# Two exp buffers and four product buffers in place of six shared ones, with the order of the heads, decays and state work rewritten in an mLSTM cross-attention and MX-FFN kernel

## The chip, the cores and the metric

One core of a Trainium2 chip runs the whole kernel. The metric is device time in microseconds (us) for one execution, as the median of several. The engines are called PE (TensorE, matmul), PEld (its weight loads), DVE (VectorE), ACT (ScalarE), POOL (GpSimd) and SP (SyncE, which here only issues DMAs). Each engine runs its own instructions strictly in program order, and they meet only at semaphores.

## The reference, cut to what matters

```python
B, S, E, NH, DH = 8, 256, 512, 16, 32              # batches, rows, width, heads, head width
x = x + mlstm(layernorm(x), ctx, ctx)              # q from x, k and v from ctx
x = x + ffn(layernorm(x))                          # MX-quantized gate, up and down products

def mlstm(q, k, v):                                # gates ig, fg: [q, k, v] @ Wi + bi, @ Wf + bf
    log_D = tril(cumsum of log_sigmoid(fg)) + ig   # 256x256 for each head
    D = exp(log_D - rowmax)
    C = (q_h @ k_h.T) / sqrt(DH) * D
    h = C / (max(|C.sum|, exp(-rowmax)) + EPS) @ v_h
    return head_layernorm(h) * ln_scale
```

## The kernel before, in words

**Stages.** First a stage of layer norm, transposes and gate products for the eight batches (to about 109 us). Then the attention stage, one step for each batch b (about 109 to 359 us). Last the FFN over 16 row tiles (from 359.5 us on). The change touches only the attention stage and the few instructions just ahead of it.

**One attention step.** A batch has 256 rows, that is two chunks of 128, and 16 heads, which are worked on in groups of four. So a step has eight numbers n: 0 to 3 are the four groups of chunk 0, 4 to 7 those of chunk 1. For each n:

- `decay(b, n)` on PE (L1242 and L1244) writes the exponent of D into the PSUM tile psB[n % 2]: a product with a mask and then one with the gate rows.
- `exps(b, n)` on ACT (L792) writes exp of it to SBUF, into the tile DC[n % 6].
- `qk(b, c)` on PE (L1230) makes the scores of a whole chunk, four groups at once, in psA.
- `c_mult(b, n)` on DVE (L1013) multiplies the scores by the exp, in place in DC[n % 6].
- `heads(b, n)` on PE (L1253) multiplies the result by the values, into the part of psA that the c_mult has just read.

`DCN = 6` buffers let ACT run ahead of DVE. Tile psB has two buffers, so decay n waits for exp n-2. Chunk 1 also gets a contribution from a carried state: `centre(b, c)` (PE, L1210) makes centred values in psC[0], ACT copies them (`copy_v`, L761), POOL weighs those of chunk 0 (`weigh`, L626), `state` (PE, L1220) makes the state, ACT copies it (`copy_state`, L787), POOL scales the queries (`carry_q`, L636) and `inter` (PE, L1263) adds the product. `copy_h` (ACT, L801) takes each chunk's result out of psA, so that the next `qk` may write there.

**What else each engine does in a step.** The step of batch b also finishes batch b-1 and prepares the FFN's weights. DVE quantizes two weight blocks (`w_front`, `w_round`, `w_back`, `w_pow`: L915 to L946), computes the variance and norm of the heads of b-1 (`head_var`, `head_norm`) and quantizes the normed row block of b-1 (`x1_stats`, `x1_round`). ACT has `round_const` (L714), which needs the `w_pow` of the same block (L933), `head_power` (L780, L781), whose result POOL turns into the scale of `head_norm`, `x1_norm` (L814), `square` (L808) and the copies of the transposed weights (`evac_gate_up`, L719) and rows (`evac_xq`, L820). PE has two `w_transpose` (L1178) and from b = 2 on an `x_transpose` (L1271); both write psC[1], and the second waits until ACT has copied out the first. POOL has `head_rsqrt` (L599 to L603), `residual` (L608, L613), `weigh`, `carry_q`, `x1_rsqrt` and `back_x` (L641).

**The order.** It is written out by hand, in one function `step` for each engine. DVE's is: c_mult 0 to 3, head_var, w_front, w_round, head_norm, w_back, c_mult 4 to 7, w_pow, x1_stats, w_front, w_round, w_back, x1_round, w_pow. ACT's ends with: evac_gate_up, exps 0 and 1 of the next batch, copy_v, exps 2 and 3 of it, square, round_const. PE's ends with decays 0 to 3, qk and centre of the next batch. SP's `turn` issues the loads of the next batch (gate rows, carry rows, context) and of later weights, each behind a wait.

Of the kernel before, what the change touches and what calls it, by code (L numbers as in the profile page):

```python
# [8 lines left out]
ALU = mybir.AluOpType  # L9
# [3 lines left out]
P = 128  # L13
# [9 lines left out]
VW = DH + 1  # L23
SPLIT = 3
DROW = 32
DCN = 6
GK = 2 * NH
UN = 1024
UB = UN // MXB
# [81 lines left out]
def bass_mlstm_cross_attention__mx_ffn_kernel(nc, x, ctx_in, wi, bi, wf, bf, ln_scale, w_gate, w_up, w_down,  # L111
# [11 lines left out]
    with ExitStack() as st:  # L123
        def sb(name, shape, dt=F32):
            return st.enter_context(nc.sbuf_tensor(name, shape, dt))
# [54 lines left out]
        Sst = [sb(f"Sst{p}", [P, HC, VW]) for p in range(2)]  # L180
        vp = [sb(f"vp{p}", [P, NCH, NH, VW]) for p in range(2)]
        vw = sb("vw", [P, NH, VW])
        DC = [sb(f"DC{n}", [P, HC * P]) for n in range(DCN)]
        hf = [sb(f"hf{p}", [P, NCH, NH, VW]) for p in range(2)]

        wgt = vw[:, :, :].rearrange("p h d -> p (h d)")[:, 0:3 * HC * GK].rearrange("p (c k) -> p c k", k=GK)
        ones = qs[0][:, 0:NCH, :].rearrange("p a t -> p (a t)")
        gn = qs[1][:, :, :].rearrange("p (a c) t -> p a c t", a=2)
        ig, ab = (DC[0][:, k * S:(k + 1) * S] for k in range(2))
        mn, f2 = (DC[1][:, k * S:(k + 1) * S] for k in range(2))  # L190
        ga, gmx = (DC[2][:, k * S:(k + 1) * S] for k in range(2))
        ng = DC[3][:, 0:S]
        fc, nms, e2, wj, g5 = mn, ab, ig, f2, ab[:, 0:P]
        spl = hf[0][:, :, :, :].rearrange("p c h d -> p (c h d)")[:, 0:SPLIT * S].bitcast(BF16) \
            .rearrange("p (s t) -> p s t", t=S)
# [148 lines left out]
        def settle(eng):  # L344
            eng.sem_inc(waits_carried, 1)
# [37 lines left out]
        def _(sp):  # L383
# [49 lines left out]
            def load_ctc(b):  # L433
                sp.dma_start(ctc[:, :], ctx_v[b][:, 0, :]).then_inc(ctc_ld, 16)
# [4 lines left out]
            def load_decay(b, p):  # L439
                rows = bass.ts(b, NH)  # L440
                for c in range(NCH):
                    r = DROW * (2 * p + c)
                    t = slice(c * P, (c + 1) * P)
                    sp.dma_start(movt[r:r + SPLIT, :, :].rearrange("s j (i t) -> s (j i) t", t=P),
                                 gs_dram[0:SPLIT, rows, t]).then_inc(d_ld, 16)
                    for s in range(SPLIT):
                        k = r + SPLIT + HC * s
                        sp.dma_start(statt[k:k + HC, :, :],
                                     gs_dram[SPLIT + s, rows, t].rearrange("(j i) t -> i j t", i=HC)).then_inc(d_ld, 16)
# [34 lines left out]
            def turn(b, p, first, weights):  # L484
                sp.wait_ge(d_mm.sem, d_mm.at(b, 1))
                settle(sp)
                load_decay(b + 1, 1 - p)
                sp.wait_ge(qs_ready.sem, qs_ready.at(b, 1))
                settle(sp)
                load_carry(b + 1)  # L490
                sp.wait_ge(state_mm.sem, state_mm.at(b, 1))
                settle(sp)
                load_ctc(b + 1)
                if weights:
                    sp.wait_ge(y_ready.sem, y_ready.unit(2 * b + B + 2))
                    settle(sp)
                    load_gate(b + 2)
                if not first:
                    store_x1(b - 1)
                    load_xr(b)  # L500
                if weights:
                    sp.wait_ge(y_ready.sem, y_ready.unit(2 * b + B + 3))
                    settle(sp)
                    load_up(b + 2)
# [33 lines left out]
        def _(gp):  # L538
# [105 lines left out]
            def step(b, p, n, first, last):  # L644
                if not first:
                    head_rsqrt(b - 1)
                if not first:
                    residual(b - 1)
                if not last:
                    carry_q(b + 1, 1 - p)  # L650
                if not first:
                    x1_rsqrt(b - 1)
                if not last:
                    weigh(b + 1, 1 - p)
                if not first:
                    back_x(b - 1)

# [37 lines left out]
        def _(act):  # L695
# [16 lines left out]
            def round_const(w, p):  # L712
                act.wait_ge(pow_ready.sem, pow_ready.unit(w))
                nc.scalar.activation(wm[:, :], wm[:, :], ACT.Identity, scale=W_SLOPE,  # L714
                                     bias=wbase[:, 0:1]).then_inc(m_ready.sem, 1)
# [46 lines left out]
                                     ACT.Copy).then_inc(vp_ready.sem, 1)  # L762

            copy_v(0, 0, 0)
            round_const(B, 0)
            act.wait_ge(decay_ready, 1)
            nc.scalar.activation(e2, nms, ACT.Exp).then_inc(gexp_ready, 1)
# [20 lines left out]
                                     ACT.Copy, scale=float(DH) ** -0.5).then_inc(state_ev.sem, 1)  # L788

            def exps(b, n):  # L790
                act.wait_ge(d_mm.sem, d_mm.at(b, n + 1))
                nc.scalar.activation(DC[n % DCN][:, :], psB[n % 2][:, :], ACT.Exp).then_inc(d_exp.sem, 1)  # L792

            def copy_h(b, p, c):
                if c == 0 and not (isinstance(b, int) and b < 2):
# [24 lines left out]
                nc.scalar.activation(spent_b[:, b, 0:NCH * E], psC[1][:, :].bitcast(BF16), ACT.Copy).then_inc(xqT_ev.sem, 1)  # L820

            def step(b, p, n, first, last):
                evac_gate_up(2 * b + B, 0, b)
                if not first:
                    head_power(b - 1)
                copy_h(b, p, 0)
                exps(b, 4)
                exps(b, 5)
                copy_v(b, p, 1)
                if not first and not (isinstance(b, int) and b == 1):  # L830
                    evac_xq(b - 2)
                copy_state(b, p)
                exps(b, 6)
                exps(b, 7)
                if not last:
                    round_const(2 * b + B + 2, 0)
                if not first:
                    x1_norm(b - 1)
                copy_h(b, p, 1)
                evac_gate_up(2 * b + B + 1, 1, b)  # L840
                if not last:
                    exps(b + 1, 0)
                    exps(b + 1, 1)
                    copy_v(b + 1, 1 - p, 0)
                    exps(b + 1, 2)
                    exps(b + 1, 3)
                square(b, p)
                if not last:
                    round_const(2 * b + B + 3, 1)

            round_const(B + 1, 1)
            for k in range(HPC):
                exps(0, k)
            pipeline2(ch, act, step)
            head_power(B - 1)

# [40 lines left out]
        def _(ve):  # L897
# [111 lines left out]

            def c_mult(b, n):  # L1010
                ve.wait_ge(qk_done.sem, qk_done.at(b, n + 1))
                ve.wait_ge(d_exp.sem, d_exp.at(b, n + 1))
                nc.vector.scalar_tensor_tensor(out=DC[n % DCN][:, :], in0=psA[:, n % HPC, :], scalar=float(DH) ** -0.5,  # L1013
                                               in1=DC[n % DCN][:, :], op0=ALU.mult, op1=ALU.mult).then_inc(c_ready.sem, 1)

            def head_var(b, p):
                n = hf[p][:, :, :, DH]
# [113 lines left out]
        def _(pe):  # L1131
# [115 lines left out]
            def heads(b, p, n):  # L1247
                c, j = divmod(n, HPC)
                if j == 0:
                    pe.wait_ge(vp_ready.sem, vp_ready.at(b, c + 1))  # L1250
                pe.wait_ge(c_ready.sem, c_ready.at(b, n + 1))
                for i4 in range(HC):
                    last = nc.tensor.matmul(psA[:, j, i4 * VW:(i4 + 1) * VW], DC[n % DCN][:, i4 * P:(i4 + 1) * P],  # L1253
                                            vp[p][:, c, HPC * i4 + j, :], start=i4 == 0, stop=c == 0, skip_group_check=True)
                last.then_inc(h_done.sem, 1)

# [14 lines left out]
                    last = nc.tensor.transpose(dst[:, k * P:(k + 1) * P], xd[:, k * P:(k + 1) * P], identb[:, :])  # L1271
                last.then_inc(xqT_mm.sem, 1)

            def decay_qk(b, p):
                decay(b, p, 0)
                qk(b, 0)
                decay(b, p, 1)

            def step(b, p, n, first, last):
                w_transpose(2 * b + B, 0, rows_order)  # L1280
                for k in range(HPC):
                    heads(b, p, k)
                decay(b, p, 4)
                decay(b, p, 5)
                centre(b, 1)
                qk(b, 1)
                if b >= 2:
                    pe.wait_ge(wT_ev.sem, wT_ev.unit(2 * b + B))
                    x_transpose(b - 2)
                state(b)  # L1290
                decay(b, p, 6)
                decay(b, p, 7)
                for k in range(HPC, 2 * HPC):
                    heads(b, p, k)
                inter(b, p)
                if b >= 2:
                    pe.wait_ge(xqT_ev.sem, xqT_ev.at(b - 2, 1))
                w_transpose(2 * b + B + 1, 1, rows_order)
                if not last:
                    decay_qk(b + 1, 1 - p)  # L1300
                    centre(b + 1, 0)
                    decay(b + 1, 1 - p, 2)
                    decay(b + 1, 1 - p, 3)

            pe.wait_ge(pool_init, 4)
            centre(0, 0)
            pe.wait_ge(gexp_ready, 2)
            for k in range(NCH + 1):
                src = e2[:, k * P:(k + 1) * P] if k < NCH else wj[:, 0:P]
                last = nc.tensor.transpose(psB[1][:, k * P:(k + 1) * P], src, ident[:, :])  # L1310
            last.then_inc(gT_mm, 1)
            pe.wait_ge(tables_ready, 2)
            pe.wait_ge(ls_ready, 1)
            pe.wait_ge(gT_ev, 1)
            decay_qk(0, 0)
            decay(0, 0, 2)
            decay(0, 0, 3)
            for b in range(B):
                step(b, b % 2, b // 2, b == 0, b == B - 1)

# [85 lines left out]
```

## Time and profile before

| what | us |
|---|---|
| median of three runs | 574.56 |
| lowest and highest of them | 566.54, 576.0 |
| the profiled execution's own time | 576.0 |
| its span, first to last instruction | 574.2 |
| PE busy / DVE busy | 500.4 / 457.6 |
| ACT busy / POOL busy | 247.3 / 203.4 |
| mean granted TensorE clock, 1 is full speed | 0.772 |

All rows below are from the one profiled execution. Its own time is 1.8 us above its span, which is what lies outside the first and last instruction. Matmuls are pipelined, so a busy PE is not PE at its peak.

### The profile page before, as it was taken

The page shows a single profiled execution, that of the slowest core. Times are in us where ns is not written, and L with a number is a line of the kernel's source. Part 1 is how long each engine was busy: PE and PEld are TensorE (multiplying, and loading weights), DVE is VectorE, ACT ScalarE, POOL GpSimd, SP SyncE. Part 2 cuts the span into 40 slices and gives each one's busy share as a digit, 9 for nine tenths or more (in the row PEclk, how much of TensorE's full clock was granted, in tenths as well). Part 3 has the DMA queues.
Part 4 walks back from the last instruction along what each step waited for, and adds up shares of the span by engine and source line. Part 5 has one row for each costly group of instructions (what it writes and reads, how often), then busy time and mean ns, then how long its engine had stood idle before and what let it go on. Part 6 is the DMA issues. An engine that isn't in the chain of part 4 may idle for free.

```text
span 574.2 us, 10310 instructions
## 1 busy us (share of the span) xinstructions
PE 500.4 (87%) x3447; PEld 340.8 (59%) x3465; DVE 457.6 (80%) x639; ACT 247.3 (43%) x343; POOL 203.4 (35%) x207
## 2 busy tenths in 40 slices
PE   1597897499989999699998999658999999999984
PEld 1497896288767877476876867224444444444441
DVE  3799996556789798999889785897888888878881
ACT  1466644223544463635354554424434343433341
POOL 3310100100253526353434534534343544344443
PEclk9979856555765667765576666879999999999996
DMA  6566320402050412314050202020111111111210
GB/s 181 196 205 220 119 91 30 133 16 92 23 166 21 129 60 90 99 56 133 1 171 16 92 1 74 1 73 12 56 44 37 37 56 53 37 37 38 72 37 37
DMA packets 30564, 43.70 MB, mean 76 GB/s; under 512 B 6980, under 2 KB 11972, under 8 KB 30532
## 3 DMA queue, kind: packets, MB, share of 16 engines
q1 hardware_dynamic: 30532, 43.26, 23.6%
q8 instruction: 21, 0.34, 0.3%
q14 instruction: 11, 0.09, 0.0%
HBM read 34.41 MB, written 8.85 MB: 75 GB/s over the span
## 4 chain that ended last, share of the span: by engine, by line
PE 63%; DVE 15%; issue 10%; POOL 6%; ACT 4%; DMA 1%; POOLq 1%; SPq 1%; DVEq 0%; ACTq 0%
PE psA L1253 10%; PE psA L1326 9%; PE psA L1335 9%; PE psC L1353 9%; PE psA L1230 4%; PE psC L1210 4%; PE psB L1244 4%; PE psB L1242 4%; PE psB L1345 3%; PE psC L1169 2%; DVE wq L941 2%; DVE wy L938 1%; PE psC L1178 1%; PE psA L1263 1%; DVE stt L953 1%
## 5 line engine op out<-in xcount | busy, mean ns | idle before, releaser
L667 POOL TENSOR_TENSOR kTa<-kTa,ps 128x1024 bf16<-128x1024 bf16 x32 | 61.1, 1911 | 102.7 <-DVE kTa L1112 102.7
L1253 PE MATMUL psA<-vp,DC 128*128 128x33 f32 x512 | 86.4, 340 | 6.3 <-DVE DC L1013 6.2
L1253 PEld LDWEIGHTS psA<-vp,DC 128*128 128x128 f32 x512 | 84.7, 262 | 9.1 <-issue 9.1
L1013 DVE SCALAR_TENSOR_TENSOR DC<-psA,DC 128x512 f32<-128x512 f32 x64 | 41.0, 684 | 31.8 <-PE psA L1230 18.2
L1326 PE MATMUL psA<-WgT,qTa 128*128 128x512 bf16 x247 | 61.4, 392 | 5.4 <-ACT qTa L820 3.3
L1353 PE MATMUL psC<-WdT,kTa 128*128 128x512 bf16 x247 | 61.7, 387 | 2.9 <-ACT kTa L867 2.4
L1335 PE MATMUL psA<-WuT,qTa 128*128 128x512 bf16 x256 | 60.8, 381 | 0.0
L867 ACT ACTIVATE kTa<-psB 128x1024 bf16<-128x1024 bf16 x32 | 32.7, 1023 | 54.6 <-PE psB L1345 54.3
L1100 DVE TENSOR_TENSOR kTa<-kTa,psA 128x1024 f32<-128x1024 f32 x32 | 39.0, 1220 | 18.0 <-PE psA L1335 18.0
L792 ACT ACTIVATE DC<-psB 128x512 f32<-128x512 f32 x64 | 38.1, 597 | 30.3 <-PE psB L1244 30.1
L626 POOL TENSOR_TENSOR vw<-vp,gT 128x528 f32<-128x528 f32 x8 | 10.2, 1279 | 113.5 <-ACT vp L761 69.4
L1353 PEld LDWEIGHTS psC<-WdT,kTa 128*128 128x128 bf16 x256 | 25.2, 99 | 33.4 <-issue 3.1
L1109 DVE TENSOR_TENSOR qTa<-kTa,pinv 128x1024 fp8e4<-128x1024 f32 x32 | 41.1, 1286 | 4.9 <-DVE pinv L921 4.0
L1335 PEld LDWEIGHTS psA<-WuT,qTa 128*128 (+1 forms) x256 | 25.2, 98 | 30.9 <-issue 1.2
L861 ACT ACTIVATE kTa<-psA 128x1024 f32<-128x1024 f32 x32 | 32.7, 1023 | 23.7 <-PE psA L1326 23.7
L1326 PEld LDWEIGHTS psA<-WgT,qTa 128*128 (+1 forms) x256 | 24.4, 101 | 29.4 <-issue 4.7
L714 ACT ACTIVATE wm<-wm,wbase 128x1024 f32<-128x1024 f32 x24 | 27.5, 1146 | 30.6 <-DVE wm L933 30.6
L915 DVE TENSOR_REDUCE pam<-kTa 128x32 f32<-128x1024 f32 x32 | 39.0, 1220 | 1.1
L1242 PE MATMUL psB<-mask,identb 128*128 128x512 bf16 x64 | 35.0, 547 | 5.6 <-DMA statt<-gate_split_scratch 5.6
L1230 PE MATMUL psA<-qTa,kTa 32*128 32x128 f32 x512 | 33.9, 428 | 4.3 <-ACT hf L801 4.3
L608 POOL TENSOR_TENSOR early<-early,lns 128x1024 f32<-128x1024 f32 x8 | 25.2, 3155 | 24.6 <-DVE early L1034 24.6
L1230 PEld LDWEIGHTS psA<-qTa,kTa 32*128 32x128 f32 x512 | 29.5, 318 | 7.5 <-issue 7.5
(131 smaller groups left out, 906.9 us busy)
## 6 DMA issues: line engine op xcount, KB each, us to landing
early<-in_x_dram SPq DMA_DIRECT2D x16, 512.0 KB, 4.1
early<-in_ctx_dram SPq DMA_DIRECT2D x8, 512.0 KB, 4.5
wraw<-in_L_ffn_w_down_dram SPq DMA_DIRECT2D x8, 512.0 KB, 5.1
wraw<-in_L_ffn_w_gate_dram SPq DMA_DIRECT2D x8, 512.0 KB, 3.8
wraw<-in_L_ffn_w_up_dram SPq DMA_DIRECT2D x8, 512.0 KB, 3.5
x_scratch<-early SPq DMA_DIRECT2D x8, 512.0 KB, 3.1
kTa<-x_scratch SPq DMA_DIRECT2D x16, 256.0 KB, 2.7
out_dram<-kTa SPq DMA_DIRECT2D x16, 256.0 KB, 2.0
```

Source lines behind the costliest of these rows:

```text
L667: nc.gpsimd.tensor_tensor(blocks(pd[h]), blocks(pc[h]), spread(ps4[h][:, :], PB), ALU.mult).then_inc(pq_ready.sem, 1)
L792: nc.scalar.activation(DC[n % DCN][:, :], psB[n % 2][:, :], ACT.Exp).then_inc(d_exp.sem, 1)
L915: return nc.vector.tensor_reduce(am, src, AX.X, ALU.max, apply_absolute_value=True)
L1013: nc.vector.scalar_tensor_tensor(out=DC[n % DCN][:, :], in0=psA[:, n % HPC, :], scalar=float(DH) ** -0.5, in1=DC[n % DCN][:, :], op0=ALU.m ...
L1100: nc.vector.tensor_tensor(pr, sg, psA[:, PC:2 * PC, :].rearrange("p a b -> p (a b)"), ALU.mult).then_inc(p_ready.sem, 1)
L1109: fch.link(nc.vector.tensor_tensor(blocks(p8), blocks(pr), spread(pinv[:, :], PB), ALU.mult, saturate=False))
L1230: last = nc.tensor.matmul(psA[:, j, i4 * P:(i4 + 1) * P], kTa[r, b, i4, c * P:(c + 1) * P], qTa[r, b, i4, c * P:(c + 1) * P], start=True, ...
L1242: nc.tensor.matmul(psB[n % 2][:, :].rearrange("p (i t) -> p i t", i=HC), identb[:, :], mask[:, :].unsqueeze(1).broadcast_to([P, HC, P]), s ...
L1253: last = nc.tensor.matmul(psA[:, j, i4 * VW:(i4 + 1) * VW], DC[n % DCN][:, i4 * P:(i4 + 1) * P], vp[p][:, c, HPC * i4 + j, :], start=i4 == ...
L1326: last = nc.tensor.matmul(psA[:, a, :], xqT[q][:, b, c * P:(c + 1) * P], WgT[:, c, h * PW + a * E:h * PW + (a + 1) * E], start=c == 0, sto ...
L1335: last = nc.tensor.matmul(psA[:, PC + a, :], xqT[q][:, b, c * P:(c + 1) * P], WuT[:, c, h * PW + a * E:h * PW + (a + 1) * E], start=c == 0 ...
L1353: last = nc.tensor.matmul(psC[p][:, :], pTs[h][:, k * P:(k + 1) * P], WdT[:, PK * h + k, :], start=h == 0 and k == 0, stop=h == 1 and k == ...
```

## The change

The six in-place buffers DC become two exp buffers `Dt` and four product buffers `CT`. The exp of n goes to Dt[n % 2] and waits until c_mult n-2 is done; c_mult n reads Dt[n % 2], writes CT[n % 4] and waits until heads n-4 is done. The orders of PE, ACT, POOL and SP are rewritten. On PE, decay n+2 now stands behind heads n, only decays 0 and 1 are issued ahead of the step, `qk` of the next batch comes last, both `centre` and `state` of the next batch are made in this step, and the first w_transpose moves behind `qk(b, 1)`. On ACT, exps 0 to 4 stand at the start of the step, behind the `round_const` that ends the step before. The order of DVE's own step is not changed.

```diff
-DCN = 6
-        DC = [sb(f"DC{n}", [P, HC * P]) for n in range(DCN)]
+        Dt = [sb(f"Dt{n}", [P, HC * P]) for n in range(2)]
+        CT = [sb(f"CT{n}", [P, HC * P]) for n in range(HPC)]
...
@@ SP, turn: load_ctc(b + 1) with its wait moves ahead of load_carry(b + 1)
@@ POOL, step
+                    weigh(b + 1, 1 - p)
                     carry_q(b + 1, 1 - p)
                 if not first:
                     x1_rsqrt(b - 1)
-                if not last:
-                    weigh(b + 1, 1 - p)
@@ ACT, ahead of the steps
             copy_v(0, 0, 0)
+            copy_v(0, 0, 1)
@@ ACT
             def exps(b, n):
+                act.wait_ge(c_ready.sem, c_ready.at(b, max(n - 1, 0)))
                 act.wait_ge(d_mm.sem, d_mm.at(b, n + 1))
-                nc.scalar.activation(DC[n % DCN][:, :], psB[n % 2][:, :], ACT.Exp).then_inc(d_exp.sem, 1)
+                nc.scalar.activation(Dt[n % 2][:, :], psB[n % 2][:, :], ACT.Exp).then_inc(d_exp.sem, 1)
...
             def step(b, p, n, first, last):
-                evac_gate_up(2 * b + B, 0, b)
+                exps(b, 0)
+                exps(b, 1)
+                exps(b, 2)
+                exps(b, 3)
+                exps(b, 4)
+                copy_h(b, p, 0)
+                exps(b, 5)
                 if not first:
                     head_power(b - 1)
-                copy_h(b, p, 0)
-                exps(b, 4)
-                exps(b, 5)
-                copy_v(b, p, 1)
+                if not last:
+                    copy_v(b + 1, 1 - p, 0)
+                evac_gate_up(2 * b + B, 0, b)
                 if not first and not (isinstance(b, int) and b == 1):
                     evac_xq(b - 2)
-                copy_state(b, p)
+                if not last:
+                    copy_v(b + 1, 1 - p, 1)
                 exps(b, 6)
                 exps(b, 7)
                 if not last:
                     round_const(2 * b + B + 2, 0)
+                copy_h(b, p, 1)
                 if not first:
                     x1_norm(b - 1)
-                copy_h(b, p, 1)
+                square(b, p)
+                if not last:
+                    copy_state(b + 1, 1 - p)
                 evac_gate_up(2 * b + B + 1, 1, b)
                 if not last:
-                    exps(b + 1, 0)
-                    exps(b + 1, 1)
-                    copy_v(b + 1, 1 - p, 0)
-                    exps(b + 1, 2)
-                    exps(b + 1, 3)
-                square(b, p)
-                if not last:
                     round_const(2 * b + B + 3, 1)
 
+            copy_state(0, 0)
             round_const(B + 1, 1)
-            for k in range(HPC):
-                exps(0, k)
@@ DVE
             def c_mult(b, n):
                 ve.wait_ge(qk_done.sem, qk_done.at(b, n + 1))
+                ve.wait_ge(h_done.sem, h_done.at(b, max(n - HPC + 1, 0)))
                 ve.wait_ge(d_exp.sem, d_exp.at(b, n + 1))
-                nc.vector.scalar_tensor_tensor(out=DC[n % DCN][:, :], in0=psA[:, n % HPC, :], scalar=float(DH) ** -0.5,
-                                               in1=DC[n % DCN][:, :], op0=ALU.mult, op1=ALU.mult).then_inc(c_ready.sem, 1)
+                nc.vector.scalar_tensor_tensor(out=CT[n % HPC][:, :], in0=psA[:, n % HPC, :], scalar=float(DH) ** -0.5,
+                                               in1=Dt[n % 2][:, :], op0=ALU.mult, op1=ALU.mult).then_inc(c_ready.sem, 1)
@@ PE
             def step(b, p, n, first, last):
-                w_transpose(2 * b + B, 0, rows_order)
                 for k in range(HPC):
                     heads(b, p, k)
-                decay(b, p, 4)
-                decay(b, p, 5)
-                centre(b, 1)
+                    decay(b, p, k + 2)
+                if not last:
+                    centre(b + 1, 0)
                 qk(b, 1)
+                w_transpose(2 * b + B, 0, rows_order)
                 if b >= 2:
                     pe.wait_ge(wT_ev.sem, wT_ev.unit(2 * b + B))
                     x_transpose(b - 2)
-                state(b)
+                if not last:
+                    centre(b + 1, 1)
+                heads(b, p, 4)
                 decay(b, p, 6)
+                heads(b, p, 5)
                 decay(b, p, 7)
-                for k in range(HPC, 2 * HPC):
-                    heads(b, p, k)
+                heads(b, p, 6)
+                heads(b, p, 7)
                 inter(b, p)
+                if not last:
+                    state(b + 1)
                 if b >= 2:
                     pe.wait_ge(xqT_ev.sem, xqT_ev.at(b - 2, 1))
                 w_transpose(2 * b + B + 1, 1, rows_order)
                 if not last:
-                    decay_qk(b + 1, 1 - p)
-                    centre(b + 1, 0)
-                    decay(b + 1, 1 - p, 2)
-                    decay(b + 1, 1 - p, 3)
+                    decay(b + 1, 1 - p, 0)
+                    decay(b + 1, 1 - p, 1)
+                    qk(b + 1, 0)
 
             pe.wait_ge(pool_init, 4)
             centre(0, 0)
+            centre(0, 1)
...
             last.then_inc(gT_mm, 1)
+            state(0)
             pe.wait_ge(tables_ready, 2)
             pe.wait_ge(ls_ready, 1)
+            decay(0, 0, 0)
             pe.wait_ge(gT_ev, 1)
-            decay_qk(0, 0)
-            decay(0, 0, 2)
-            decay(0, 0, 3)
+            decay(0, 0, 1)
+            qk(0, 0)
```

## Rows read from the trace of the kernel before

**Rows 1.** The page: busy us and share of each engine over the span

```profile
PE 500.4 (87%) x3447; PEld 340.8 (59%) x3465; DVE 457.6 (80%) x639; ACT 247.3 (43%) x343; POOL 203.4 (35%) x207
```

**Rows 2.** Windows, one for a step: from to, length, busy us, PEclk, DMA

```profile
111.90:143.90 32.00, 32.00 (x232) 24.60 (x231) 19.98 (x25) 10.02 (x15) 1.95 (x2) 0.50 0.24 76
...
271.90:304.20 32.30, 29.88 (x252) 23.52 (x249) 27.56 (x41) 16.08 (x25) 13.88 (x14) 0.64 0.25 84
...
335.80:359.50 23.70, 22.19 (x202) 17.87 (x203) 16.14 (x27) 12.66 (x20) 12.12 (x12) 0.64 0.13 45
```

**Rows 3.** Waits of DVE, 240.7 to 335.8 us (three steps): total, times, longest

```profile
DVE DC L1013 <- ACT DC L792: 4.6, 3, 2.0
DVE DC L1013 <- PE psA L1230: 2.8, 2, 1.5
```

**Rows 4.** Timeline of DVE, steps 4 to 7: start, us, line, operation, count [idle before]

```profile
243.06 0.20 DVE L1019 SCALAR_TENSOR_TENSOR sm<-hf 128x32 f32<-128x32 f32 x1
...
250.75 1.22 DVE L1034 TENSOR_TENSOR early<-hf,sm 128x1024 f32<-128x1024 f32 x1
...
253.02 1.28 DVE L1013 SCALAR_TENSOR_TENSOR DC<-psA,DC 128x512 f32<-128x512 f32 x2
255.42 1.33 DVE L1013 SCALAR_TENSOR_TENSOR DC<-psA,DC 128x512 f32<-128x512 f32 x2 [1.11 <-ACT DC L792]
...
271.94 2.47 DVE L1013 SCALAR_TENSOR_TENSOR DC<-psA,DC 128x512 f32<-128x512 f32 x4
...
320.74 1.29 DVE L1013 SCALAR_TENSOR_TENSOR DC<-psA,DC 128x512 f32<-128x512 f32 x2 [1.48 <-ACT DC L792]
...
335.82 2.48 DVE L1013 SCALAR_TENSOR_TENSOR DC<-psA,DC 128x512 f32<-128x512 f32 x4
```

**Rows 5.** Timeline of PE, steps 2 and 3

```profile
178.35 7.01 PE L1253 MATMUL psA<-vp,DC 128*128 128x33 f32 x32 [0.51 <-DVE DC L1013]
185.17 0.61 PE L1242 MATMUL psB<-mask,identb 128*128 128x512 bf16 x1
185.72 0.60 PE L1244 MATMUL psB<-movt,statt 32*128 32x512 bf16 x1
...
187.32 2.08 PE L1210 MATMUL psC<-cen,kTa 128*128 128x128 f32 x8
189.33 2.09 PE L1230 MATMUL psA<-qTa,kTa 32*128 32x128 f32 x32
191.35 1.03 PE L1271 MATMUL psC<-identb,xc 128*128 128x128 bf16 x8
...
222.25 0.39 PE L1244 MATMUL psB<-movt,statt 32*128 32x512 bf16 x1
222.70 3.73 PE L1253 MATMUL psA<-vp,DC 128*128 128x33 f32 x32
```

**Rows 6.** Groups by line over the span: count | busy us, mean ns | idle before

```profile
L1013 DVE SCALAR_TENSOR_TENSOR DC<-psA,DC 128x512 f32<-128x512 f32 x64 | 41.0, 684 | 31.8 <-PE psA L1230 18.2 <-ACT DC L792 13.5
L792 ACT ACTIVATE DC<-psB 128x512 f32<-128x512 f32 x64 | 38.1, 597 | 30.3 <-PE psB L1244 30.1
L714 ACT ACTIVATE wm<-wm,wbase 128x1024 f32<-128x1024 f32 x24 | 27.5, 1146 | 30.6 <-DVE wm L933 30.6
```

**Rows 7.** Timelines of ACT and POOL, step 4: head_power, head_rsqrt

```profile
245.46 0.23 ACT L780 ACTIVATE sm<-sm 128x32 f32<-128x32 f32 x1 [2.62 <-DVE sm L1029]
...
246.02 0.24 POOL L599 TENSOR_TENSOR sm<-sm 128x32 f32<-128x32 f32 x1 [3.51 <-ACT sm L781]
...
247.08 1.32 POOL L603 TENSOR_TENSOR sm<-sm 128x32 f32<-128x32 f32 x1
```

**Rows 8.** Timelines: start of step 0 (DVE), end of step 7 (ACT)

```profile
111.89 0.69 DVE L1013 SCALAR_TENSOR_TENSOR DC<-psA,DC 128x512 f32<-128x512 f32 x1 [4.82 <-PE psA L1230]
...
355.29 1.52 ACT L814 ACTIVATE early<-early,nb,rs 128x512 f32<-128x512 f32 x2 [4.14 <-POOL nb L554]
357.09 0.62 ACT L801 ACTIVATE hf<-psA 128x528 f32<-128x528 f32 x1 [0.29 <-PE psA L1263]
```

More of the change, by code:

```diff
@@ L188, in bass_mlstm_cross_attention__mx_ffn_kernel @@
         gn = qs[1][:, :, :].rearrange("p (a c) t -> p a c t", a=2)
[L189 to L192, printed above, removed]
+        ig, ab = (Dt[0][:, k * S:(k + 1) * S] for k in range(2))
+        mn, f2 = (Dt[1][:, k * S:(k + 1) * S] for k in range(2))
+        ga, gmx = (CT[0][:, k * S:(k + 1) * S] for k in range(2))
+        ng = CT[1][:, 0:S]
         fc, nms, e2, wj, g5 = mn, ab, ig, f2, ab[:, 0:P]
@@ L487, in turn @@
                 load_decay(b + 1, 1 - p)
+                sp.wait_ge(state_mm.sem, state_mm.at(b, 1))
+                settle(sp)
+                load_ctc(b + 1)
                 sp.wait_ge(qs_ready.sem, qs_ready.at(b, 1))
@@ L490, in turn @@
                 load_carry(b + 1)
-                sp.wait_ge(state_mm.sem, state_mm.at(b, 1))
-                settle(sp)
-                load_ctc(b + 1)
                 if weights:
@@ L1252, in heads @@
                 for i4 in range(HC):
-                    last = nc.tensor.matmul(psA[:, j, i4 * VW:(i4 + 1) * VW], DC[n % DCN][:, i4 * P:(i4 + 1) * P],
+                    last = nc.tensor.matmul(psA[:, j, i4 * VW:(i4 + 1) * VW], CT[n % HPC][:, i4 * P:(i4 + 1) * P],
                                             vp[p][:, c, HPC * i4 + j, :], start=i4 == 0, stop=c == 0, skip_group_check=True)
@@ L1272, in x_transpose @@
                 last.then_inc(xqT_mm.sem, 1)
[L1274 to L1277, printed above, removed]
             def step(b, p, n, first, last):
-                w_transpose(2 * b + B, 0, rows_order)
                 for k in range(HPC):
                     heads(b, p, k)
-                decay(b, p, 4)
-                decay(b, p, 5)
-                centre(b, 1)
+                    decay(b, p, k + 2)
+                if not last:
+                    centre(b + 1, 0)
                 qk(b, 1)
+                w_transpose(2 * b + B, 0, rows_order)
                 if b >= 2:
```

## The prediction

> **What bounds the kernel now.** I read the page first, then the windows by step, the waits, the timelines of the steps and the groups by line. On the page the reader is to see two engines near full, PE at 87% and DVE at 80%, over stages of different kinds [rows 1]. The change touches only the attention steps, so these decide. I number them 0 to 7 and count each from its c_mult 0, the four products at the head of DVE's step. Step 0 took 32.0 us, with DVE busy for 20.0 of them and PE for all 32.0 at a granted clock of 0.50, the lower level (1.2 GHz). Step 5 took 32.3 us, with PE busy for 29.9 at a mean clock of 0.64 and DVE for 27.6 [rows 2]. From 143.9 us, the start of step 1, to 335.8 us, that of step 7, are six steps, 32.0 us each. Step 7 runs 23.7 us to the FFN's first product.
>
> In the steady steps DVE hardly waits: 7.4 us in three steps before a c_mult, and next to nothing elsewhere, 4.6 for an exp and 2.8 for qk [rows 3]. So 2.5 us a step is all that a better order can give back there. DVE's own chain fills the rest: from the end of c_mult 3 to that of w_back 10.0 us (243.06 to 253.02) with nothing between, and c_mult 0 starts without idle behind w_pow at 271.94 [rows 4]. The four c_mults there take 2.47 us because six buffers let ACT have all four exps ready. PE is nearly as full, since at the lower clock its work fills a step; but DVE is the engine whose order the change leaves alone, while the order of those who feed it changes.
>
> **The change, part by part.** *c_mult 2 and 3.* Now decay 2 stands behind heads 0 on PE, and decay 3 behind heads 1. DVE waits in order. Costs, at the lower clock: heads 1.75 us (7.01 / 4), decay 1.08 (start to start of the pair, twice 0.54), centre 2.0 and qk 2.0 (next starts less own) [rows 5]; exp 0.60, c_mult 0.68 [rows 6]. The hand-over c_mult to heads takes 0.15; those from decay to exp and exp to c_mult I put at 0.04 and 0.10, estimates no larger than it. From c_mult 0: heads 0 runs 0.83 to 2.58, decay 2 to 3.66, exp 2 to 4.30, c_mult 2 to 5.08. Heads 1 ends at 5.41, decay 3 at 6.49, exp 3 at 7.13, c_mult 3 at 7.91. It was 2.47, so DVE loses 5.4 us. At the upper clock heads cost 0.93 (3.73 / 4) and decay 0.64 (from two pairs, 0.32 each half) [rows 5], and the same ladder ends at 5.4.
>
> *DVE's first long piece* is unchanged, 10.0 us [rows 4]. But head_power now stands behind exps 5, so behind decay 5, which ends at 12.15; exp 5 ends at 12.8, head_power (0.49) at 13.3, and POOL's chain of 2.4 us (246.02 to 248.40) at 15.75 [rows 7]. DVE wants that result at 15.5. It waits 0.3 us, and could do c_mult 4 at 18.15.
>
> *PE between the halves.* Behind decay 5 come centre to 14.15, qk to 16.15, w_transpose (0.83, of the shape of x_transpose, whose row has 1.03 [rows 5]) to 17.0. Then x_transpose must wait for ACT's copy of the same PSUM tile, to 18.05 (1.05, between an exp of half its size at 0.60 and a round_const of its own size at 1.15 [rows 6]), and takes 1.0, to 19.0; that wait was hidden behind the heads before. The second centre ends at 20.0 or 21.0 by the clock. DVE's 2.5 us of waits before are gone here, since qk is early enough.
>
> *c_mult 6 and 7.* Again decay 6 stands behind heads 4 and decay 7 behind heads 5. With the lower clock throughout, heads 4 ends at 22.75, decay 6 at 23.8, c_mult 6 at 25.3, decay 7 at 26.65, c_mult 7 at 28.1. With the upper clock from 19.0 on, c_mult 7 ends at 24.6. I take 25.0: a second group of heads shows 7.0 us at the lower clock and 3.73 at the upper [rows 5], and all seven steps behind step 0 had it at 3.7 to 5.4, reached after a dense stretch of decays, centre and qk like the one here.
>
> *DVE's second long piece*, c_mult 7 to the next c_mult 0, was 15.2 us in step 4 (256.75 to 271.94) and 13.8 in step 6 (322.03 to 335.82) [rows 4]. It holds no edited work. I take 14.1, as three of four such steps lay at 13.5 to 13.8.
>
> *The start of a step.* ACT's last round_const waits for w_pow, which is DVE's last instruction. exps 0 of the next batch used to stand ahead of it and now stands behind it. So between w_pow and c_mult 0 come 1.15 us of round_const and 0.60 of exp [rows 6] and three hand-overs, 2.0 us in all. Before, nothing stood there. PE is ready by then: heads 7 ends near 26, and behind it inter and state take 2.5, transpose, decays and qk 5.0, so it ends near 34, at the lower clock near 38.
>
> Step: 25.0 + 14.1 + 2.0 = 41.1 us, against 32.0. Six of them add 54.6.
>
> *Step 0* has no head_var or head_norm and ran at the lower clock. c_mult 3 ends at 7.9, DVE's piece of 6.6 at 14.5, qk lets c_mult 4 go at 15.9, c_mult 7 ends near 26.1 by the same ladder, 7.7 us of weight work (as from 132.96 to 140.7 before) and 2.0 of start follow: 35.8 against 32.0, so 3.8 more. Its beginning is 1.1 later, because decay 1 (1.08) now comes ahead of qk, on which c_mult 0 waited at 111.89 [rows 8]. state(0), the second centre and copy_v fall into the wait for the gate rows' DMA and cost nothing; without that cover they cost some 3 us.
>
> *Step 7* ends with c_mult 7 near 24 where it was 16.1. copy_h, at 357.09, comes some 6.2 us later, and x1_norm (1.52, before at 355.29) now stands behind it [rows 8]. So the row block that the FFN's start waits for comes 8.5 us later. ACT also does square (1.05) ahead of the last weight copy; that is inside the 8.5.
>
> *At nothing:* weigh ahead of carry_q on POOL, which has 18 us free in each step [rows 2]; the swap of two DMA issues on SP, whose waits (state, POOL's queries) are both met early; the wait of c_mult for heads n-4, long done at n = 4. If POOL were late with weigh, state would be, but it has until 31 us. Nothing is saved in work: every instruction stays, in count and size.
>
> Sum: 54.6 + 4.9 + 8.5 = 68.0. On the profiled execution's own 576.0 us that makes 644 us. The median of the runs is 1.4 lower, which is inside the rounding of the terms.
>
> **A page against the trace.** Heads at 178.35 took 7.01 us behind 0.51 us of idle, and those at 222.70 took 3.73 behind none [rows 5]; clocks of 0.50 and 0.64 are means of the two levels [rows 2]. The Trainium skill, "TensorE: Matmul & The Clock Gate" (section "The HAM clock gate"), says that half rate is the default and only activity lifts it, and that idle returns PE to it. In my schedule PE idles some 6 us ahead of every step, so by that rule the first half runs slow, as I took it; if the second half does too, it is the first rival below.
>
> **The rivals.** *Low clock throughout.* c_mult 7 ends at 28.1, a step takes 44.2, six add 73, and with 5 for step 0 and 11 for step 7 the time is 665. For it: step 0 stayed at 0.50 though PE was never idle. Against: all later steps rose to 0.55 and more.
>
> *Upper clock in both halves.* c_mult 3 ends at 5.4, c_mult 7 at 20.8, a step takes 36.9, six add 29; with 5 and 5 the time is 615. For it: behind runs of heads alone the clock was low again in the rows before (decays of 1.08 at 185.17), and such runs are gone. Against: the idle ahead of the step.
>
> *Faster.* If the waits that go (2.5 us a step) outweigh those that come, seven steps give 17 us, 559. The place is c_mult 2, 3, 6 and 7 and the start of a step; it decides at 2.5 us of new wait in a step. For it: the wait for qk disappears. Against: even at the upper clock the two ladders cost 2.9 each, and the start 2.0.
>
> *No change.* If the orders only shuffle time that PE, busy for 30 of 32 us, would take anyway, the kernel stays at 576. It would need DVE to have free time; it has 2.5 to 4 us.
>
> **How the numbers follow.** The forecast has 0.50, low clock 0.20, upper clock 0.25, faster 0.02, no change 0.03. The range is 615 to 668: from the upper-clock case to just above the low-clock one. A change of 2% is about what a measurement of this kernel can tell from none, and all cases but two are above it: faster 0.02, same 0.03, slower 0.95.
>
> **What would show it.** In the profile after: DVE waits before c_mult 2, 3, 6 and 7 for an exp, near 5 us in each half; a wait of 2 us at every c_mult 0, released by ACT; ladders of heads, decay, exp, c_mult in the timeline; x_transpose idle for 1 us behind ACT; steps of about 41 us; the FFN stage as before. The prediction is wrong if exps 0 of a step starts ahead of the round_const, if c_mults 0 to 3 stay within 3 us, or if the steps' mean clock leaves 0.5 to 0.7.

## The result and the profile after

The changed kernel takes 635.04 us (median; 631.04 to 640.59) against 574.59 for the kernel before, a ratio of 1.1095 with a 95% interval of 1.1024 to 1.1166. The forecast was 644, in a range of 615 to 668. The profiled execution took 635.27 us with a span of 633.5. Some executions of either kernel come out 1 to 2% longer than the rest; medians and ranges here are over all executions, and ratios over the shorter ones alone.

The page of the changed kernel: busy us and share of each engine, to be set beside [rows 1].

```profile
PE 519.4 (82%) x3465; PEld 355.1 (56%) x3465; DVE 453.5 (72%) x639; ACT 247.2 (39%) x343; POOL 208.0 (33%) x207
```

DVE, at 453.5 us busy against 457.6 [rows 1], has the same 639 instructions and even 4 us less busy time in a span that is 59 us longer. The loss is waiting, not work. The page's groups by line say where: c_mult waited 31.8 us in all before [rows 6] and 95.4 now, almost all of it for an exp. That is 63.6 us more, where the span grew by 59.3.

```profile
L1016 DVE SCALAR_TENSOR_TENSOR CT<-psA,Dt 128x512 f32<-128x512 f32 x64 | 42.7, 688 | 95.4 <-ACT Dt L793 87.8 <-PE psA L1233 7.6
L713 ACT ACTIVATE wm<-wm,wbase 128x1024 f32<-128x1024 f32 x24 | 27.6, 1149 | 58.5 <-DVE wm L935 58.5
```

The windows by step of the changed kernel (from to, length, busy us of PE, PEld, DVE, ACT, POOL, then the mean granted clock) answer to [rows 2].

```profile
108.60:140.80 32.20, 29.23 (x240) 22.23 (x240) 19.13 (x24) 12.03 (x18) 2.32 (x2) 0.61 0.21 63
140.80:182.30 41.50, 33.11 (x240) 25.25 (x240) 27.13 (x40) 14.01 (x23) 14.06 (x13) 0.54 0.26 78
182.30:222.00 39.70, 30.85 (x248) 23.79 (x248) 27.57 (x40) 15.03 (x24) 14.72 (x14) 0.63 0.21 69
222.00:261.70 39.70, 30.83 (x248) 23.60 (x248) 27.68 (x40) 15.08 (x24) 14.68 (x13) 0.59 0.22 68
...
384.60:417.00 32.40, 26.42 (x165) 20.18 (x166) 15.16 (x26) 10.78 (x17) 7.88 (x10) 0.55 0.10 33
```

Steps 1 to 6 took 39.7 to 41.5 us, 40.6 on average, against 32.0. DVE is still busy for 27 to 28 of them. Step 3 is typical. Its timeline on DVE (start, us, line, count, idle before) answers to [rows 4]:

```profile
222.00 1.29 DVE L1016 SCALAR_TENSOR_TENSOR CT<-psA,Dt 128x512 f32<-128x512 f32 x2 [1.77 <-ACT Dt L793]
226.45 0.69 DVE L1016 SCALAR_TENSOR_TENSOR CT<-psA,Dt 128x512 f32<-128x512 f32 x1 [3.16 <-ACT Dt L793]
229.26 0.69 DVE L1016 SCALAR_TENSOR_TENSOR CT<-psA,Dt 128x512 f32<-128x512 f32 x1 [2.11 <-ACT Dt L793]
...
238.46 1.23 DVE L1037 TENSOR_TENSOR early<-hf,sm 128x1024 f32<-128x1024 f32 x1 [0.89 <-POOL sm L603]
...
240.74 1.28 DVE L1016 SCALAR_TENSOR_TENSOR CT<-psA,Dt 128x512 f32<-128x512 f32 x2
243.97 0.69 DVE L1016 SCALAR_TENSOR_TENSOR CT<-psA,Dt 128x512 f32<-128x512 f32 x1 [1.95 <-ACT Dt L793]
245.51 0.69 DVE L1016 SCALAR_TENSOR_TENSOR CT<-psA,Dt 128x512 f32<-128x512 f32 x1 [0.85 <-ACT Dt L793]
...
259.27 0.69 DVE L935 TENSOR_SCALAR wm<-wy 128x1024 int32<-128x1024 int32 x1
261.73 0.69 DVE L1016 SCALAR_TENSOR_TENSOR CT<-psA,Dt 128x512 f32<-128x512 f32 x1 [1.78 <-ACT Dt L793]
```

Read the six waits in turn: 1.8 us at the start of the step, 3.2 and 2.1 in the first ladder, 0.9 for head_norm, 2.0 and 0.9 in the second ladder. Together they are 10.7 us, where the kernel before had 2.5 a step [rows 3]. That is 8.2 more, and the step of 39.7 is 7.7 longer than the mean of 32.0, so the waits account for the loss. What makes them is on PE and ACT, in the timeline of the same step:

```profile
222.84 1.89 PE L1256 MATMUL psA<-vp,CT 128*128 128x33 f32 x8 [7.33 <-DVE CT L1016]
224.54 0.61 PE L1245 MATMUL psB<-mask,identb 128*128 128x512 bf16 x1
225.09 0.60 PE L1247 MATMUL psB<-movt,statt 32*128 32x512 bf16 x1
225.62 1.92 PE L1256 MATMUL psA<-vp,CT 128*128 128x33 f32 x8
...
240.29 0.62 PE L1274 MATMUL psC<-identb,xc 128*128 128x128 bf16 x8 [1.21 <-ACT WgT L718]
240.75 1.11 PE L1213 MATMUL psC<-cen,kTa 128*128 128x128 f32 x8
241.69 0.98 PE L1256 MATMUL psA<-vp,CT 128*128 128x33 f32 x8
...
246.26 1.92 PE L1256 MATMUL psA<-vp,CT 128*128 128x33 f32 x8 [0.46 <-DVE CT L1016]
```

```profile
220.26 1.15 ACT L713 ACTIVATE wm<-wm,wbase 128x1024 f32<-128x1024 f32 x1 [5.62 <-DVE wm L935]
221.32 1.06 ACT L793 ACTIVATE Dt<-psB 128x512 f32<-128x512 f32 x2
225.72 0.60 ACT L793 ACTIVATE Dt<-psB 128x512 f32<-128x512 f32 x1 [3.34 <-PE psB L1247]
```

PE idles 7.3 us until c_mult 0 is there, though decay 2, right behind heads 0 in its queue, needs nothing that c_mult 0 makes. It needs only that exp 0 has read the same PSUM tile. But exp 0 is late too: it stands on ACT behind round_const and so behind DVE's w_pow. Decay 2 ends at 225.69, exp 2 starts at 225.72, and c_mult 2 at 226.45. ACT in turn sits idle until DVE's w_pow and does round_const before the exp that DVE then waits for.

### The profile page after: what moved, and what is told of

Read it like the earlier page. It is cut to its first block, busy times and chain, and to the rows that moved or that the text cites. A ratio compares the mean times of both kernels' runs of the same rounds, so it can differ in the third digit from the quotient of the medians.

```text
span 633.5 us, 10373 instructions
## 1 busy us (share of the span) xinstructions
PE 519.4 (82%) x3465; PEld 355.1 (56%) x3465; DVE 453.5 (72%) x639; ACT 247.2 (39%) x343; POOL 208.0 (33%) x207
## 4 chain that ended last, share of the span: by engine, by line
PE 36%; DVE 32%; issue 18%; POOL 8%; ACT 4%; DMA 1%; DVEq 1%; POOLq 1%; SPq 0%; ACTq 0%
PE psA L1256 10%; PE psA L1330 5%; PE psA L1339 5%; POOL kTa L666 5%; PE psB L1247 3%; DVE qTa L1112 3%; DVE kTa L1103 3%; DVE pam L917 3%; PE psC L1213 3%; DVE wq L943 3%; DVE wy L940 3%; PE psB L1245 2%; DVE wam L917 2%; DVE wm L935 2%; PE psB L1349 2%
## 5 line engine op out<-in xcount | busy, mean ns | idle before, releaser
L1256 PE MATMUL psA<-vp,CT 128*128 128x33 f32 x512 | 107.2, 370 | 50.0 <-DVE CT L1016 49.9
L1256 PEld LDWEIGHTS psA<-vp,CT 128*128 128x128 f32 x512 | 100.5, 293 | 68.4 <-issue 64.3
L1016 DVE SCALAR_TENSOR_TENSOR CT<-psA,Dt 128x512 f32<-128x512 f32 x64 | 42.7, 688 | 95.4 <-ACT Dt L793 87.8
L793 ACT ACTIVATE Dt<-psB 128x512 f32<-128x512 f32 x64 | 37.3, 594 | 91.4 <-PE psB L1247 91.4
L1330 PE MATMUL psA<-WgT,qTa 128*128 128x512 bf16 x256 | 65.2, 401 | 7.4 <-ACT qTa L821 4.3
L1357 PE MATMUL psC<-WdT,kTa 128*128 128x512 bf16 x256 | 61.9, 386 | 2.4 <-ACT kTa L869 2.4
L1112 DVE TENSOR_TENSOR qTa<-kTa,pinv 128x1024 fp8e4<-128x1024 f32 x32 | 39.2, 1226 | 5.9 <-DVE pinv L923 5.0
L599 POOL TENSOR_TENSOR sm<-sm 128x32 f32<-128x32 f32 x8 | 6.3, 786 | 110.1 <-ACT sm L781 110.1
L1245 PE MATMUL psB<-mask,identb 128*128 128x512 bf16 x64 | 36.6, 572 | 2.8 <-DMA statt<-gate_split_scratch 2.8
L641 POOL TENSOR_TENSOR xc<-xc,xs 128x1024 bf16<-128x1024 bf16 x8 | 17.0, 2121 | 62.3 <-DVE xc L1064 62.3
L1247 PE MATMUL psB<-movt,statt 32*128 32x512 bf16 x64 | 36.0, 563 | 0.0
```

The costliest lines, as they stand in the source:

```text
L793: nc.scalar.activation(Dt[n % 2][:, :], psB[n % 2][:, :], ACT.Exp).then_inc(d_exp.sem, 1)
L1016: nc.vector.scalar_tensor_tensor(out=CT[n % HPC][:, :], in0=psA[:, n % HPC, :], scalar=float(DH) ** -0.5, in1=Dt[n % 2][:, :], op0=ALU.mul ...
L1112: fch.link(nc.vector.tensor_tensor(blocks(p8), blocks(pr), spread(pinv[:, :], PB), ALU.mult, saturate=False))
L1245: nc.tensor.matmul(psB[n % 2][:, :].rearrange("p (i t) -> p i t", i=HC), identb[:, :], mask[:, :].unsqueeze(1).broadcast_to([P, HC, P]), s ...
L1247: nc.tensor.matmul(psB[n % 2][:, :], statt[r, j, :], movt[r, j, :], start=False, stop=True, skip_group_check=True).then_inc(d_mm.sem, 1)
L1256: last = nc.tensor.matmul(psA[:, j, i4 * VW:(i4 + 1) * VW], CT[n % HPC][:, i4 * P:(i4 + 1) * P], vp[p][:, c, HPC * i4 + j, :], start=i4 == ...
```

## The experiments

Each ran beside the kernel before on the same chip, and ratios are to that kernel, with 95% intervals (a2 and a6 have none). The experiments fell on four chips, where the kernel before had medians of 572.3 to 576.0. The changed kernel was not run beside them, so a difference from its 635.04 of less than about 4 us says nothing.

**Exps 0 and 1 ahead of round_const (a1_exps_first), changed kernel.**

```diff
-                exps(b, 0)
-                exps(b, 1)
                 exps(b, 2)
...
                 if not last:
+                    exps(b + 1, 0)
+                    exps(b + 1, 1)
                     round_const(2 * b + B + 3, 1)
```

> The changed kernel with one move on ACT: exps 0 and 1 of the next batch go ahead of the round_const that ends a step. Theory (DVE's in-order chain sets a step): the wait of 1.8 us at each of the seven later c_mult 0 goes, steps fall from 40.6 to 38.8 us, the time from 635 to about 622. Rival (PE at the lower clock is the bound, DVE's waits only mirror it): the 1.8 us come back at c_mult 2 or 4 and the time stays within 4 us of 635.

Measured 619.5 us, 1.0758 (1.0727 to 1.079), some 15 below the changed kernel, where seven waits of 1.8 make 12.5. In the timeline of DVE, c_mult 0 of a step now stands right behind w_pow (215.10 + 0.69), with no idle before it:

```profile
215.70 1.28 DVE L1018 SCALAR_TENSOR_TENSOR CT<-psA,Dt 128x512 f32<-128x512 f32 x2
```

The wait was worth at least its full length. That PE's clock or total was the bound of the changed kernel is refuted.

**Six in-place buffers back, orders as changed (a5_six_buffers).**

```diff
-        Dt = [sb(f"Dt{n}", [P, HC * P]) for n in range(2)]
-        CT = [sb(f"CT{n}", [P, HC * P]) for n in range(HPC)]
+        DC = [sb(f"DC{n}", [P, HC * P]) for n in range(DCN)]
...
-                act.wait_ge(c_ready.sem, c_ready.at(b, max(n - 1, 0)))
-                ve.wait_ge(h_done.sem, h_done.at(b, max(n - HPC + 1, 0)))
```

> The changed kernel with the six in-place buffers back and their waits gone, all orders as changed. Theory (the order on PE and ACT, not the number of buffers, makes the waits): the same time within 3 us, 635, c_mult 2 still 4.5 us behind c_mult 0. Rival (two exp buffers throttle ACT): the waits before c_mult 2, 3, 6 and 7 shrink and the time falls by 20 us or more.

Measured 633.94 us, 1.0975 (1.093 to 1.1019). DVE waited 84.4 us for exps, where it was 87.8. With these orders the number of buffers is not the cause.

**Two and four buffers alone, orders as before (b1_buffers_alone).** The same edit the other way round, in the kernel before.

> The kernel before with the buffers of the change alone (two for the exps, four for the products, with their waits), all orders as before. Theory: the two later exps of a half must wait for the c_mult two back, so the four c_mults take 2.8 to 3.2 us instead of 2.5; one or two tenths of a us in a step, 575 within 1%. Rival (two exp buffers throttle ACT): steps of 34 us or more, 590 and above.

Measured 574.4 us, 0.992 (0.985 to 0.999). In the kernel before, the headline of the change costs nothing.

**round_const first, in the kernel before (b2_round_first).**

```diff
                 if not last:
+                    round_const(2 * b + B + 3, 1)
                     exps(b + 1, 0)
                     exps(b + 1, 1)
                     copy_v(b + 1, 1 - p, 0)
                     exps(b + 1, 2)
                     exps(b + 1, 3)
                 square(b, p)
-                if not last:
-                    round_const(2 * b + B + 3, 1)
```

> The kernel before with one move on ACT: the last round_const of a step ahead of the four exps of the next batch and of copy_v. Theory: c_mult 0 waits 1.8 us for round_const and exp, and decays 2 and 3, which wait for exps 0 and 1, come late too, so c_mult 3 ends some 3 to 4 us later in each of seven steps: 595 to 603. Rival (PE is the bound): within 1% of 575.

Measured 594.47 us, 1.0307 (1.0277 to 1.0338): 18 to 20 us for one move of an instruction that no one needs early, just under the low edge of what was expected. DVE's waits for an exp rose to 29.5 us from 13.5 [rows 6]. A wait put in alone costs about as much as the same wait taken out gives back (18 to 20 against 15).

**Decays 6 and 7 ahead of heads 4 (a2_second_ladder), changed kernel.**

```diff
-                heads(b, p, 4)
                 decay(b, p, 6)
-                heads(b, p, 5)
                 decay(b, p, 7)
+                heads(b, p, 4)
+                heads(b, p, 5)
                 heads(b, p, 6)
```

> The changed kernel with decays 6 and 7 ahead of heads 4 on PE. Theory (DVE's chain, with PE's middle stretch as the next bound): c_mult 4 stays 18.7 us behind c_mult 0, the exps 6 and 7 come as soon as the second centre and the two decays are done, so c_mult 7 ends near 23 instead of 25.4: some 2 us in each step, 619 to 624. Rival (each ladder costs its full 5 us on its own): 600. Rival (PE's total is the bound): 635.

Measured 625.12 us (617.05 to 628.66), a gain of 10, which is 1.4 us in a step, a little less than expected.

**Decays 2 and 3 ahead of heads 0 (a3_first_ladder), changed kernel.**

```diff
                 for k in range(HPC):
                     heads(b, p, k)
-                    decay(b, p, k + 2)
+                    if k < 2:
+                        decay(b, p, k + 4)
...
                     qk(b + 1, 0)
+                    decay(b + 1, 1 - p, 2)
+                    decay(b + 1, 1 - p, 3)
```

> The changed kernel with decays 2 and 3 ahead of heads 0, behind qk of the batch, and decays 4 and 5 behind heads 0 and 1. Theory: c_mult 3 ends near 3 us instead of 7.95, but head_norm now waits 3 to 4 us, because head_power on ACT still stands behind copy_h and exps 5, and c_mult 4 comes near 16.5 instead of 18.7; with the second ladder left as it is a step gains 1 to 2 us: 622 to 628. Rival (the ladder's 5.0 us are all gained): 600. Rival (PE's total is the bound): 635.

Measured 618.44 us (614.41 to 625.89), 1.0801 (1.0716 to 1.0886): a gain of 17 where 7 to 13 was expected. The new wait named in the theory is there: head_norm waited 26.1 us for POOL in the profiled execution (625.89 us, the slowest of the four), with 8.8 in the changed kernel. It took back about half of the 33 us by which the waits for an exp fell (87.8 to 54.6). The ladder did not go whole: in step 3 decay 2, now ahead of heads 0, starts only when exp 0 is done (218.00, behind 6.26 us of idle), and c_mult 3 ends 3.6 us behind c_mult 0, where it was 8.0 in the changed kernel and 2.5 in the kernel before.

**Both moves (a4b_both_ladders), and both with a1's (a4_all_three).**

> Both moves of the decays in one kernel. Theory: c_mult 7 ends near 21.5, a step takes 37, the time is about 611; the wait at c_mult 0 of 1.8 us and a head_norm wait of 3 to 4 us stay. Rival (each ladder is worth its full 5 us): 565.

> Both moves of the decays and exps 0 and 1 ahead of the last round_const. Theory: the 1.8 us at each start of a step come off as well, about 599, still some 24 us above the kernel before, which is head_power's place and the wait of x_transpose for ACT's copy. Rival (the three edits explain the whole loss): 575.

Measured 610.62 us, 1.0678 (1.0602 to 1.0753), and 590.69 us, 1.0331 (1.0262 to 1.04). The first met its number. The second came 8 us lower than expected: the start of a step was worth 20 us here, more than the 12.5 of its wait. The waits behind it shrank as well: between the two traces those for an exp fell from 38.7 to 19.7 us and head_norm's from 26.1 to 21.0. PE's mean granted clock rose too (0.733 to 0.762), and its share in this is not known. What is left for DVE to wait for in the last of these kernels (total, times, longest) is mostly this:

```profile
DVE early L1039 <- POOL sm L603: 21.0, 8, 5.2
DVE CT L1018 <- ACT Dt L793: 19.7, 19, 2.4
```

**head_power ahead of copy_h and exps 5 as well (a7_head_power), and the first w_transpose and its copy back at the start (a8_transpose_back).**

```diff
+                if not first:
+                    head_power(b - 1)
                 copy_h(b, p, 0)
                 exps(b, 5)
-                if not first:
-                    head_power(b - 1)
```

> The kernel with all three moves undone, and head_power on ACT ahead of copy_h and exps 5. Theory: head_norm's wait for POOL (21 us in total) goes, but c_mults 6 and 7 are held by PE's second centre, which stands behind x_transpose and its wait for ACT, so their wait grows by nearly as much: 591 falls by 3 us at most, to 588. Rival (DVE's waits add up): 573.

> As the kernel before it, and the first w_transpose with its copy on ACT back at the start of the step, so that x_transpose no longer waits 1.2 us for the copy and the transpose's 0.8 us fall into PE's idle time ahead of heads 0. Theory: PE's way to the second centre is 2 us shorter, c_mults 6 and 7 come 2 us earlier in six steps: 12 to 14 us below the kernel before it, about 575, the time of the kernel before the change. Rival (that wait was covered): no gain.

The first measured 589.07 us, 1.0366 (1.0277 to 1.0456). head_norm's waits for POOL fell from 21.0 us to 2.8, and yet the kernel gained next to nothing (the ratio was 1.0331 before this move, on another chip), since the waits before c_mult grew by 24 (36.5 + 19.2 against 19.7 + 12.3):

```profile
DVE CT L1018 <- ACT Dt L793: 36.5, 19, 5.3
DVE CT L1018 <- PE psA L1235: 19.2, 10, 6.0
```

The second measured 578.6 us (570.08 to 581.15), 1.0205 (1.0108 to 1.0303): 10 below on the same chip, where 12 to 14 was expected, with the waits for an exp down to 16.4. So PE's way to the second centre, that is the first w_transpose and x_transpose's wait for ACT's copy, held the decays behind it and through them c_mults 6 and 7. The edit moves both at once, so their shares are not known. The kernel now stands 1 to 3% above the kernel before, where the changed kernel stood 10 to 12% above it, and has the two and four buffers in place. In one place they are not quite free here: exp 2 must wait until c_mult 0 has read its buffer, and by then ACT is in round_const. The timeline of DVE shows the wait at c_mult 2; what it costs was not measured.

```profile
167.80 1.29 DVE L1018 SCALAR_TENSOR_TENSOR CT<-psA,Dt 128x512 f32<-128x512 f32 x2 [0.60 <-ACT Dt L793]
```

**head_power between copy_h and exps 5 alone (a6_head_power_alone), changed kernel.**

> The changed kernel with head_power on ACT between copy_h and exps 5, nothing else. Theory: head_norm's wait of 0.9 us in six steps goes and c_mult 4 comes 0.9 earlier, but heads 4 stands behind PE's second centre, which ends at nearly the same moment as c_mult 4 did, so a step gains 0 to 0.3 us: 633 to 635. Rival (DVE's waits add up): 629 or less.

Measured 631.44 us (628.34 to 634.4). That lies between the two, and the spread of the runs covers both. In the trace half of head_norm's 0.9 us stayed, and the wait of c_mult 6 was 3.76 us in the one step where it had been 1.95 at a higher clock. This one is inconclusive.

**An attempt at a faster kernel: qk and decays 6 and 7 early (b3_qk_decays_early), kernel before.**

```diff
                 decay(b, p, 5)
-                centre(b, 1)
                 qk(b, 1)
+                decay(b, p, 6)
+                decay(b, p, 7)
+                centre(b, 1)
...
                 state(b)
-                decay(b, p, 6)
-                decay(b, p, 7)
```

On ACT, exps 6 and 7 move ahead of copy_v in the same way.

> The kernel before with its own two remaining waits of DVE attacked: on PE qk(b, 1) ahead of centre(b, 1), and decays 6 and 7 directly behind qk; on ACT exps 6 and 7 ahead of copy_v. Theory (DVE's in-order chain sets the steady steps): up to 2.5 us in each of six steps, and the 5 us wait of step 0 for qk, go: 560 to 566, faster than both kernels. Rival (PE is the second bound, a few tenths behind): 570 to 575, as DVE then waits for heads and copy_h at the start of the next step.

Measured 573.12 us (567.35 to 579.37), 1.0088 (1.0032 to 1.0144): no gain, where 560 to 566 was expected. The windows of its steps 0 to 2 show where the gain of step 0 went (columns as above):

```profile
110.30:132.30 22.00, 21.21 (x232) 16.25 (x231) 19.98 (x24) 9.90 (x15) 3.11 (x2) 0.81 0.34 110
132.30:167.20 34.90, 34.17 (x245) 26.66 (x241) 28.52 (x41) 14.36 (x22) 11.70 (x12) 0.50 0.24 78
167.20:202.10 34.90, 34.90 (x259) 26.14 (x258) 29.24 (x42) 16.04 (x25) 13.57 (x13) 0.55 0.26 79
```

Step 0 fell from 32.0 to 22.0 us, at a clock of 0.81. Steps 1 and 2 then ran at 0.50 and 0.55 with PE busy for 34.2 and 34.9 us, and took 34.9 each, against 30.1 and 32.0 in the kernel before. PE, near its lower clock, is the second bound that the rival named, as far as these windows show; no run tests it alone. The kernel before was not beaten.

## Why the prediction was right

*The bound and the mechanism.* DVE's order, untouched, set the steps, and what fed it came late. Every place at which a wait was forecast has one in the trace, and a1, b2, a5 and b1 separate the orders from the buffers.

*First ladder.* c_mult 2 and 3 were forecast to start 4.40 and 7.23 us behind c_mult 0; in step 3 they started 4.45 and 7.26 behind it. All of the first half ran at the lower clock, as taken.

*Start of a step.* 2.0 us forecast, 1.78 measured.

*PE between the halves.* x_transpose's wait was put at 1.05 us and is 1.21. head_norm's was put at 0.3 and is 0.9, mostly because POOL's chain took 3.2 us (235.20 to 238.42) and not 2.4.

*c_mult 7.* Forecast 25.0 us behind c_mult 0; 24.2 in step 3, and 24.2 to 26.6 over steps 1 to 6, 25.4 on average. The forecast chose 25.0 between 24.6 and 28.1 by the clock that it expected, so part of this closeness is luck. The second long piece was 13.4 on average, with 14.1 forecast; in the kernel before it had taken 13.5 to 16.3 us in these six steps, so 14.1 was a choice as well. The two misses are of opposite sign. A step: 41.1 forecast, 40.6 measured.

*Step 0 was missed.* It was to take 3.8 us more and took 0.3 more (32.3 against 32.0). The term that failed is the lower clock for all of it: c_mult 7 was put at 26.1 and came at 22.8, since the clock rose in its second half (mean 0.61, where the kernel before had 0.50). The rest of the step came as forecast: c_mult 3 ended at 8.0 (7.9) and c_mult 4 started at 16.2 (15.9).

*The sum.* In us of the profiled executions: start +1.1 (1.1 forecast), step 0 +0.3 (3.8), six steps +51.8 (54.6), step 7 to the FFN's first product +8.7 (8.5), together 61.9 against 68.0. Outside the forecast, the stage ahead of the steps was 4.4 shorter in this execution (the store of the gate rows was issued at 97.69 and not at 102.08) and the FFN 1.8 longer (216.5 against 214.7). That makes the 59.3 between the spans. The store's time differs from one execution to the next (99.36 in a1, 103.71 in a4_all_three, both with this opening), so the 4.4 need not be owed to the change; the FFN's 1.8 I did not explain.

*The rivals.* "Low clock throughout" and "upper clock in both halves" lie on either side of what happened: behind 7.3 us of idle PE ran its first half at the lower clock, and in step 3 it was at the upper level only from 240.3 to about 246, in the second half. The Trainium skill, "TensorE: Matmul & The Clock Gate" (section "The HAM clock gate"), has idle returning PE to half rate and activity lifting it; by that the trace agrees in the first half. Idle is not all of it: heads 7 (246.26) took 1.92 us again, as at the lower level, behind only 0.46 us of idle. The fear that the second half would stay low came true only in part. "Faster" and "no change" are out. But "PE takes the time anyway", wrong here, is what b3 ran into.

## What to carry to other kernels

An engine that runs in order passes on every wait of those that feed it, so cost an edit of the order by writing down the ladder from one engine to the next, with durations from the trace; here that came within 0.1 us for the first ladder, while step 0, where the clock decided, was 3.5 us off. Producers that need nothing from the consumer (decay, exp) belong ahead of the instruction that waits for it, and a side task that waits for the consumer's last instruction belongs behind them. Waits that hide one another don't add up: ask of each which one is due next, and look whether another engine's total, at its lower clock, stands a few per cent behind, as PE's did in b3.

## What was not expected of the hardware

POOL's first two small products of head_rsqrt took 1.12 and 1.28 us in step 3, against 0.24 for the first of them before [rows 7]. The timelines of POOL and DVE in the changed kernel:

```profile
235.20 1.12 POOL L599 TENSOR_TENSOR sm<-sm 128x32 f32<-128x32 f32 x1 [13.20 <-ACT sm L781]
236.40 1.28 POOL L600 TENSOR_TENSOR sm<-sm 128x32 f32<-128x32 f32 x1
...
235.00 1.22 DVE L940 SCALAR_TENSOR_TENSOR wy<-wy,wm 128x1024 f32<-128x1024 f32 x1
...
236.34 1.23 DVE L943 SCALAR_TENSOR_TENSOR wq<-wy,wm 128x1024 bf16<-128x1024 f32 x1
```

In just these times DVE ran two operations with two SBUF tensors each (235.00 to 236.22 and 236.34 to 237.57), and POOL's ended 0.1 us behind DVE's. The trace of the kernel before has the counterpart: its 0.24 us fell beside a TENSOR_REDUCE of DVE (245.35 to 246.57), which reads one tensor, and its third product of 128x32, at 247.08 [rows 7], took 1.32 us beside this one, which reads two:

```profile
247.07 1.23 DVE L928 TENSOR_TENSOR wy<-wraw,winv 128x1024 f32<-128x1024 f32 x1
```

The Trainium skill, "SBUF — State Buffer" (section "Who interferes with whom"), says that a DVE instruction with two inputs in SBUF contends with a POOL instruction that reads SBUF, over a pair of ports that they share as an exclusive lock. The trace agrees, with some 1 us a product. No run moved the two apart to test it. Before, one of the four operations of the chain was held, and now two are, which is most of the 0.6 us by which head_norm's wait was undersized.
